# First batch and last output of a two-phase graph network: loads by row block, scores without the stacked copy, a shared last residual

### What does this kernel compute?

```python
h = relu(layernorm(x))                                    # x: 16 x 512 x 384, f32
q, k, v = (split_heads(h @ W + b) for W, b in ...)        # 12 heads of 32
s = q @ k.T / sqrt(32) + beta * adj                       # where adj > 0, else -9e15
x = x + merge_heads(softmax(s) @ v)                       # attention phase
h = relu(layernorm(x))
for wl, bl, ws, bs, wr, br, g, beta in two_layers:        # convolution phase
    delta = softmax(h @ h.T / sqrt(384)) * adj
    attn = delta / (delta.sum(-1) + 1e-10)
    ctx = (attn * upper) @ (h @ wl.T + bl) + diag(attn) * (h @ ws.T + bs) \
        + (attn * lower) @ (h @ wr.T + br)
    h = relu(layernorm(ctx) * g + beta)
x = x + h
```

### Which lines change?

The input of the first batch comes in four loads, one for each row block, and VectorE aggregates the statistics block by block. The small constants are loaded from ScalarE's queue. Fewer dummy matmuls run; the transposes of the first batch go row block by row block, and its projections wait for one chunk at a time. The splits of the second and third weight move behind the rectified features, and the third behind the first query part. The first four units take their scores straight from the projected rows, in four matmuls over 32 partitions each; two of them stand between the projections of v. In the last step the residuals are shared out: ScalarE rectifies and GpSimd adds row blocks 0 and 1, VectorE does blocks 2 and 3.

```diff
@@ -206,7 +207,7 @@
         Z_STEPS = [11, 12, 12, 13]
         HT_STEPS = [17, 18, 19]
         V_STEPS = [22, 23, 24, 33, 34, 36, 38, 39, 41, 42, 44, 46]
-        WARM_UP = [36, 12]
+        WARM_UP = [22, 6]
         T_LAG, PV_LAG, PV_EVERY = 3, 11, 8
         RING = 12
 
@@ -250,14 +251,10 @@
 
         @block.sync
         def _(sp):
-            sp.dma_start(x_norm[:, :, :], x_v[0]).then_inc(x_in, 16)
+            for r in range(R):
+                sp.dma_start(x_norm[:, r], x_v[0][:, r]).then_inc(x_row_in[r], 16)
             for m, w in enumerate((wq, wk, wv)):
                 sp.dma_start(w_raw[m], w.rearrange("(c p) n -> p c n", p=P)).then_inc(weights_in[m], 16)
-            for m, v in enumerate((bq, bk)):
-                sp.dma_start(bias_qk[:, m, :], v.rearrange("(t p) -> p t", p=P),
-                             allow_slow_non_contiguous=True).then_inc(consts_in, 16)
-            sp.dma_start(bias_v[:, :], bv.partition_broadcast(P)).then_inc(consts_in, 16)
-            sp.dma_start(neg_beta[:, :], beta.partition_broadcast(P)).then_inc(consts_in, 16)
             sp.dma_start(adj_raw[:, :, :], adj_v[0]).then_inc(adj_in, 16)
 
             def stack_group(b, par, t):
@@ -426,6 +423,15 @@
                 if ch == C - 1:
                     last.then_inc(v_mm, 1)
 
+            def unstacked_scores(n):
+
+                t, r, h = unit(n)
+                for k, (q, key) in enumerate(STACKED):
+                    last = nc.tensor.matmul(ps_scores[n % 2][:, :], qk_src[cols(h, HD), 0, q, cols(r)],
+                                            qk_src[cols(h, HD), 0, key, :],
+                                            start=(k == 0), stop=(k == len(STACKED) - 1))
+                last.then_inc(scores_mm, 1)
+
             def transpose_chunk(k):
 
                 m, ch = CHUNKS[k]
@@ -453,12 +459,17 @@
                     if cur:
 
                         t, r, h = unit(n)
-                        if r == 0:
+                        early = not prev and n < 2
+                        unstacked = not prev and n < HG
+                        if not unstacked and (r == 0 or (not prev and n < 2 * HG)):
                             pe.wait_ge(stack_in[t][h % HG], b * PER_HEAD + PER_HEAD)
-                        if prev or n >= 2:
+                        if not early:
                             pe.wait_ge(shifted, b * UN + n - 1)
-                        nc.tensor.matmul(ps_scores[n % 2][:, :], stack[:, h, 0, cols(r)], stack[:, h, 1, :],
-                                         start=True, stop=True).then_inc(scores_mm, 1)
+                        if unstacked and not early:
+                            unstacked_scores(n)
+                        elif not unstacked:
+                            nc.tensor.matmul(ps_scores[n % 2][:, :], stack[:, h, 0, cols(r)], stack[:, h, 1, :],
+                                             start=True, stop=True).then_inc(scores_mm, 1)
                     u = n - T_LAG
                     if (u >= 0 and cur) or (u < 0 and prev):
                         pe.wait_ge(exp_done, b * UN + u + 1)
@@ -546,22 +557,31 @@
             pe.wait_ge(ident_ready, 2)
             for n in range(WARM_UP[0]):
                 nc.tensor.matmul(ps_scores[n % 2][:, 0:P], ident[:, :], ident[:, :], start=True, stop=True)
-            pe.wait_ge(z_ready, R)
-            for ch in range(C):
-                transpose_h(0, ch)
+            for r in range(R):
+                pe.wait_ge(z_ready, r + 1)
+                for ch in range(C):
+                    last = nc.tensor.transpose(ps_mm[ch][:, cols(r)], z[:, r, cols(ch)], ident[:, :])
+                    if r == R - 1:
+                        last.then_inc(ht_mm, 1)
             for n in range(WARM_UP[1]):
                 nc.tensor.matmul(ps_scores[n % 2][:, 0:P], ident[:, :], ident[:, :], start=True, stop=True)
-            pe.wait_ge(h_hi_ready, C)
-            pe.wait_ge(h_lo_ready, C)
             for m in range(2):
                 pe.wait_ge(w_lo_ready, m + 1)
                 for ch in range(C):
+                    if m == 0:
+                        pe.wait_ge(h_hi_ready, ch + 1)
+                        pe.wait_ge(h_lo_ready, ch + 1)
                     project_qk(0, m, ch)
             pe.wait_ge(w_lo_ready, 3)
             for r in range(R):
                 v_bank_free(0, r)
                 for ch in range(C):
                     project_v(r, ch)
+                if r == 1:
+                    pe.wait_ge(qk_hi, 2)
+                    pe.wait_ge(qk_lo, 2)
+                    for n in range(2):
+                        unstacked_scores(n)
             walk(pe, body)
             pe.wait_ge(h_hi_ready, NB * C + C)
             pe.wait_ge(h_lo_ready, NB * C + C)
@@ -631,10 +651,16 @@
                 act.wait_ge(weights_in[m], 16)
                 act.activation(w_hi[:, m], w_raw[m], ACT.Copy, scale=W_SCALE[m]).then_inc(w_hi_ready, 1)
 
-            for m in range(3):
-                weights_hi(m)
+            for m, v in enumerate((bq, bk)):
+                act.dma_start(bias_qk[:, m, :], v.rearrange("(t p) -> p t", p=P),
+                              allow_slow_non_contiguous=True).then_inc(consts_in, 16)
+            act.dma_start(bias_v[:, :], bv.partition_broadcast(P)).then_inc(consts_in, 16)
+            act.dma_start(neg_beta[:, :], beta.partition_broadcast(P)).then_inc(consts_in, 16)
+            weights_hi(0)
             for ch in range(C):
                 relu_h(0, ch)
+            for m in (1, 2):
+                weights_hi(m)
             act.wait_ge(consts_ready, 2)
             for m in range(2):
                 move_qk(0, 0, 0, m, False)
@@ -647,9 +673,11 @@
                 if r == 0:
                     if last:
                         dve.wait_ge(hand_over.x1_loaded, R * 16)
-                    else:
-                        dve.wait_ge(x_in, c * 16 + 16)
+                    elif c > 0:
+                        dve.wait_ge(x_in, c * 16)
                     dve.wait_ge(aggr_done, c * R)
+                if c == 0:
+                    dve.wait_ge(x_row_in[r], 16)
                 x = next_x[:, r, 0:D] if last else x_norm[:, r]
                 nc.vector.bn_stats(bn[:, r, :], x).then_inc(stats_done, 1)
 
@@ -759,6 +787,8 @@
                             chunk_hi(CHUNK_STEPS.index(n - 1))
                         if n - 2 in NEXT_HT_STEPS:
                             split_h(NB, NEXT_HT_STEPS.index(n - 2))
+                    if not prev and n in (2, 3):
+                        move_v(0, 0, n, False)
                     if cur:
 
                         t, r, h = unit(n)
@@ -785,8 +815,8 @@
 
             for r in range(R):
                 stats(0, r)
-            for r in range(R):
                 aggregate(0, r)
+
             def weights_lo(m):
 
                 dve.wait_ge(w_hi_ready, m + 1)
@@ -799,15 +829,15 @@
             weights_lo(0)
             for ch in range(C):
                 split_h(0, ch)
-            weights_lo(1)
-            weights_lo(2)
             dve.wait_ge(consts_in, 64)
             nc.vector.tensor_scalar(bias_qk[:, 0, :], bias_qk[:, 0, :], QSCALE, None, ALU.mult).then_inc(consts_ready, 1)
             nc.vector.tensor_scalar(neg_beta[:, :], neg_beta[:, :], -1.0, None, ALU.mult).then_inc(consts_ready, 1)
             dve.wait_ge(consts_ready, 2)
-            for m in range(2):
-                split_qk(0, 0, 0, m)
-            for r in range(R):
+            weights_lo(1)
+            split_qk(0, 0, 0, 0)
+            weights_lo(2)
+            split_qk(0, 0, 0, 1)
+            for r in range(2):
                 move_v(0, 0, r, False)
             walk(dve, body)
 
@@ -968,7 +1001,10 @@
                         sp.sem_inc(settled_sp, 1)
                         load_adj(i * 2 + 2 + q, q)
                     for r in range(R):
-                        sp.wait_ge(y_done, i * 2 * R + q * R + r + 1)
+                        if not following and q == 1 and r >= SHARED_ROWS:
+                            sp.wait_ge(last_done, r - SHARED_ROWS + 1)
+                        else:
+                            sp.wait_ge(y_done, i * 2 * R + q * R + r + 1)
                         sp.sem_inc(settled_sp, 1)
                         sp.dma_start(out_v[i * 2 + q][:, r], y[:, r]).then_inc(stored, 16)
                         if following:
@@ -1046,6 +1082,11 @@
                 pool.tensor_tensor(rows[:, m, 1, r, :], full[:, k % 4, :],
                                    rows[:, m, 0, r, :].bitcast(F32), ALU.subtract).then_inc(rows_lo, 1)
 
+            def add_shared(r):
+
+                pool.wait_ge(y_rectified, r + 1)
+                pool.tensor_tensor(y[:, r], y[:, r], x1[1][:, r], ALU.add).then_inc(y_done, 1)
+
             def pair(i, leading, following):
                 for s in range(STEPS):
                     e, l, q = i * STEPS + s, s // 2, s % 2
@@ -1065,6 +1106,8 @@
                     split_rows(e, 7)
                     mask_diagonal(e, 3)
```

(30 more changed lines are left out.)

### What does the profiler show before the change?

How to read it: one execution, slowest core, us unless ns; L and a number is a source line. 1 busy time by engine, 2 the same in 40 slices (tenths; PEclk the granted TensorE clock), 3 DMA queues, 4 the chain that set the end, 5 groups by cost and what they waited for, 6 DMA issues and landing times.

```text
span 2366.0 us, 54639 instructions
## 1 busy us (share of the span) xinstructions
PE 2336.1 (99%) x19542; PEld 2152.2 (91%) x19542; DVE 1825.0 (77%) x4560; ACT 1402.4 (59%) x3181; POOL 922.2 (39%) x963
## 2 busy tenths in 40 slices
PE   9999999999999999997999999999999999999998
PEld 8888888888888888886999999999999999999998
DVE  6777887877777787776778778697786886877867
ACT  5889998898899899886343333333323333333232
POOL 3322333222322333210536454545454544544544
PEclk9999999999999999999999999999999999999999
DMA  6456665655556655662102010010110100201000
GB/s 188 112 142 157 166 155 142 164 136 130 132 142 163 166 149 148 153 164 90 45 19 72 1 63 28 19 53 20 37 54 19 45 28 19 72 1 63 28 1 27
DMA packets 123643, 207.77 MB, mean 88 GB/s; under 512 B 18416, under 2 KB 63984, under 8 KB 123376
## 3 DMA queue, kind: packets, MB, share of 16 engines
q1 hardware_dynamic: 122864, 203.23, 32.6%
q10 hardware_dynamic: 512, 1.05, 0.2%
HBM read 78.39 MB, written 25.17 MB: 44 GB/s over the span
## 4 chain that ended last, share of the span: by engine, by line
PE 49%; DVE 2%; issue 1%; ACT 0%; DVEq 0%; SPq 0%; DMA 0%; POOLq 0%; POOL 0%
PE b_ps_rows L1124 25%; PE b_ps_mixed L1157 12%; PE ps_scores_or_u L39 8%; PE b_ps_t L1141 2%; PE b_ps_t L1101 2%; DVE x_res_or_z L1286 1%; PE ps_scores_or_u L1116 1%; DVE x_or_mixed L1357 0%; DVE b_bn_m L1364 0%; DVE h_lo L1292 0%; DVE b_mv_m L1369 0%; PE b_ps_mixed L1087 0%; DVE z_or_y L1392 0%; DVE z_or_y L1399 0%; DVE adj_or_delta L1308 0%
## 5 line engine op out<-in xcount | busy, mean ns | idle before, releaser
L617 ACT ACTIVATE a_probs<-a_probs,a_neg_max 128x512 f32<-128x512 f32 x768 | 554.1, 723 | 56.2 <-DVE a_neg_max L774 43.4
L471 PE MATMUL a_ps_probs_t<-ident,a_probs 128*128 128x128 f32 x3072 | 462.4, 273 | 4.8 <-ACT a_probs_t L610 3.1
L471 PEld LDWEIGHTS a_ps_probs_t<-ident,a_probs 128*128 128x128 f32 x3072 | 370.4, 140 | 88.3 <-issue 17.4
L1046 POOL TENSOR_TENSOR b_rows<-b_full,b_rows 128x384 fp32r<-128x384 f32 x256 | 277.8, 1085 | 336.6 <-ACT b_rows L1223 336.6
L610 ACT ACTIVATE a_probs_t<-a_ps_probs_t 128x512 f32<-128x512 f32 x592 | 350.1, 591 | 65.2 <-PE a_ps_probs_t L471 64.8
L460 PE MATMUL ps_scores_or_u<-a_stack 128*128 128x512 f32 x768 | 337.8, 440 | 3.5 <-DMA a_stack<-a_qk_src 2.0
L774 DVE CUSTOM_DVE_ANT_0 a_probs<-ps_scores_or_u,neg_adj_or_x 128x512 f32<-128x512 f32 x384 | 261.1, 686 | 91.8 <-PE ps_scores_or_u L460 84.2
L1223 ACT ACTIVATE b_rows<-b_full 128x384 fp32r<-128x384 f32 x256 | 134.3, 524 | 320.7 <-DVE b_full L1339 319.9
L774 DVE CUSTOM_DVE_ANT_0 a_probs<-ps_scores_or_u,a_neg_adj_odd 128x512 f32<-128x512 f32 x384 | 260.9, 685 | 82.2 <-PE ps_scores_or_u L460 80.3
L394 POOL TENSOR_TENSOR x_or_mixed<-x_or_mixed,x_res_or_z 128x384 f32<-128x384 f32 x60 | 61.0, 1016 | 454.8 <-DVE x_or_mixed L725 454.8
L1157 PE MATMUL b_ps_mixed<-b_rows,b_at 128*128 128x384 f32 x1152 | 227.4, 341 | 0.2 <-DVE b_w_lo L1263 0.2
(11 more groups left out here) (140 smaller groups left out, 5428.6 us busy)
## 6 DMA issues: line engine op xcount, KB each, us to landing
a_stack<-a_qk_src SPq DMA_DIRECT2D x760, 128.0 KB, 2.6
adj_or_delta<-in_adj_dram SPq DMA_DIRECT2D x16, 1024.0 KB, 9.3
x_or_own<-in_x_dram SPq DMA_DIRECT2D x16, 768.0 KB, 6.9
x_res_or_z<-in_x_dram SPq DMA_DIRECT2D x16, 768.0 KB, 5.0
x_dram<-x_or_mixed SPq DMA_DIRECT2D x64, 192.0 KB, 2.5
out_dram<-z_or_y SPq DMA_DIRECT2D x64, 192.0 KB, 2.3
b_adj_even<-in_adj_dram SPq DMA_DIRECT2D x8, 1024.0 KB, 5.0
b_adj_odd<-in_adj_dram SPq DMA_DIRECT2D x8, 1024.0 KB, 7.1
```

The source lines that it names most:

```text
L471: last = nc.tensor.transpose(ps_probs_t[u % 2][:, cols(k)], probs[:, u % 4, cols(k)], ident[:, :])
L617: act.activation(probs[:, n % 4, :], probs[:, n % 4, :], ACT.Exp, scale=-1.0, bias=neg_max[:, n:n + 1], accum_out=row_sum[:, par, r, h:h + ...
L1046: pool.tensor_tensor(rows[:, m, 1, r, :], full[:, k % 4, :], rows[:, m, 0, r, :].bitcast(F32), ALU.subtract).then_inc(rows_lo, 1)
```

### What were the times without the change?

| what | value |
|---|---|
| time, median of 3 runs (lowest to highest) | 2369.76 us (2367.06 to 2370.54) |
| the profiled execution: its own time, its span | 2368.31 us, 2366.0 us |
| busy: TensorE, VectorE, ScalarE, GpSimd | 2336.1, 1825.0, 1402.4, 922.2 us |
| TensorE busy, 0 to 11, 11 to 22, 22 to 29, 29 to 40 us | 9.43, 11.00, 5.07, 10.84 us |
| granted TensorE clock in the same four stretches | 1.00, 1.00, 0.99, 0.69 |
| TensorE busy, VectorE busy in the last 16 us | 7.54, 11.90 us |

### What was expected?

TensorE was taken as busy throughout the middle, so only the first batch's start and the last's end could move. Start 2 + 2.9 = 4.9 us, with the end's 0.8 us, made 5.7 us less: 2364.0 us, within 2360.5 to 2368.

### Faster or slower?

The edit hardly moved the run time (-0.15%).

| | kernel before | changed kernel |
|---|---|---|
| median (lowest to highest) of 22 runs each | 2368.70 us (2366.97 to 2373.19) | 2365.53 us (2363.99 to 2367.58) |
| ratio, 95% interval | 1 | 0.9985 (0.9979 to 0.9991) |
| the profiled execution: its own time, its span | 2368.31, 2366.0 us | 2366.39, 2364.6 us |

The change is faster by 3.2 us of 2369, or 0.15%: the forecast direction, little over half of the forecast 5.7 us.

What follows compares the result with a forecast made beforehand.

Steps and rivals of the forecast that it cites:

- its start: Start of the first batch, up to unit 4's scores: gains 2 + 2.9 = 4.9 us.
- The direct scores: First four units on TensorE, without the wait for the stacked copy: 7.0 us in place of 9.85, 2.9 us less.
- The shared residuals: End of the last step: two of four residuals stay on VectorE, and the last store follows about 0.8 us earlier.
- The projections of v: Start of the first batch on TensorE: estimated to start 2 us earlier.
- Four loads: Input of the first batch: the last block's statistics on VectorE end perhaps 1.3 us earlier.
- The long warm-up: Start on TensorE: the projections of q and k no longer queue behind it; no separate size.
- The third weight's split: Start: the query split and the constants stand ahead of the third weight part, giving back some 1.4 us.
- The strongest way to no gain: Projections: thinner warm-up and weight waits lower the clock, giving back 4 to 5 us, for 2368.5 us; no change 0.38.

### Why was the prediction right in its direction and too large in its start?

The time moved because the first four units no longer wait for the stacked copy of queries and keys. From the first v projection to unit 4's scores the kernel before took 16.3 us, with waits for that copy and matmuls of 0.80 us at a low clock behind them; the changed kernel takes 13.5 us, without a wait and at full clock. Between 29 and 40 us the mean granted clock was 0.69, 0.69 and 0.84 in the three profiles whose units wait for the copy, and 1.00 in the five without. With the direct scores taken out of the change alone, that stretch took 15.4 us and 2.1 us of the change's 3.2 us went (2367.60 us against 2365.53); the rest was not to be told from the kernel before (ratio 0.9995, 0.9987 to 1.0004). Put alone into the kernel before, the direct scores gave 1.5 us (ratio 0.9992, 0.9984 to 1.0001, an interval that reaches 1). So the traces show the step, and the medians agree with it.

Step by step:

- **The direct scores were forecast at 2.9 us,** four short matmuls a unit in place of the wait for the copy and its slow matmuls. From the start of v, as two of the direct units stand inside it, they brought 16.29 - 13.52 = 2.8 us. Right, for the reason given: no wait for the copy, and no low clock after it.
- **The shared residuals were forecast at 0.8 us,** for two residuals fewer on VectorE. From the first row block of the last step to the end it took 15.4 us against 16.2, in the changed kernel and with this part alone. The size is right in part by luck: the residuals shrank by 0.94 us, the last shift took 0.74 us longer beside GpSimd's addition (1.35 us against 0.61), and the new order of the last step, which had no price, started the last row block 0.4 us sooner; the store after VectorE's end was 0.2 us shorter.
- **The projections of v were to start 2 us earlier. This is the step that failed.** They start at 21.34 us in the profile of the changed kernel, and at 19.91 and 20.03 us in two variants with the same loads (the scores from the stacked copy again; 36 first dummies again). The kernel before has 19.44 us, and 20.11 and 20.52 us with only the shared residuals or only the direct scores put in. The forecast 2 us are in none of these; what is left of the sum, 2.8 and 0.8 us, is 3.6 us against the measured 3.2.
- **What failed in it was the arrival of the input.** Four loads were priced at 1.3 us earlier statistics, as if the last block would land no later than the single load did. It landed at 8.81 us against 5.36, and the last statistics ended at 9.37 us against 7.30, 2.1 us later. The move of the constants to ScalarE's queue had no price in the sum: the two bias vectors are loaded element by element, as packets of 4 bytes, and they and a 192 KB broadcast ran beside the input's queue from the first microsecond. With the constants put back behind the weights the last block landed at 6.60 us, the last statistics ended at 7.16 us, v started at 18.21 us, unit 4 at 31.73 us instead of 34.86, and the median was 2363.89 us, 4.9 us under the kernel before. So even then the four loads alone brought the statistics 0.1 us, not 1.3. The remaining 6.60 against 5.36 us is the price of four loads instead of one; a single load beside the constants landed at 6.45 us.
- **The long warm-up was named as a hold on the projections of q and k, but had no price of its own.** In three executions with the head of the kernel before, v started 7.9 us after the end of the first 36 dummies (11.49, 12.17 and 12.57 us). The normalised rows were ready at 10.88, 11.12 and 10.94 us, and the transposes behind the dummies started at 11.34, 12.00 and 12.41 us: the warm-up held them by 0.5 to 1.5 us. The shorter warm-up does free them, and then the input's arrival holds them: v started 11.3 to 11.6 us after the last block where the clock stayed full, 12.5 us where it fell (all with four loads).
- **The third weight's split, now behind the query's, was to give back 1.4 us.** It is the last thing that v waits for: 0.65 us in the changed kernel, 0.23 to 0.85 us in the four variants with this order.
- **The strongest way to no gain that was named, a low clock in the projections, came earlier and smaller in the profiled execution:** the clock was low from 12.0 to about 15.4 us, after TensorE had idled 3.4 us, on the transposes (2.75 us instead of 1.71) and the second dummies, and the projections of q and k ran at 1.00. It cost about 1 us of v's start, not 4 to 5, and did not decide the sign. With 36 dummies in place of 22 the clock was full there and v started 1.3 us earlier, but the median was 2366.22 us, not below the changed kernel's 2365.53.

The forecast time, 2364.0 us, came nearer than the forecast gain by luck: it was counted from 2369.76 us, and the kernel before measured 2368.70 us beside the changed one.

The Trainium skill, in "DMA: Bandwidth & Descriptors", section "Issuing engines are not separate DMA queues", says that transfers started by different engines run on the same 16 DMA engines and interleave. The trace agrees: with 1088 packets of the constants on ScalarE's queue in the first 12 us, the last of the four input blocks on SyncE's queue landed at 8.81 us, and at 6.60 us with the constants behind the weights.

On the clock, "TensorE: Matmul & The Clock Gate" of the Trainium skill, section "What's actually happening", says that the throttled state is the default and activity releases it. Here the granted clock fell to half (0.50, the lower of its two levels, 1.2 GHz) after the idle 3.40 us and rose again during the second dummies, which agrees.

What stays open: why four loads of 192 KB land 1.2 us later than one of 768 KB with the constants out of the way. SyncE took 1.82 us to issue the four and 0.45 us to issue the one, so a late issue of the last is enough to explain it, but no run separated the issue from the transfers. Nor does a run tell the two element-wise vectors from the broadcast beside them. How many runs carry the low clock at 12 us is not known either: of the 22 runs of the changed kernel 10 have a mean granted clock of 0.998 and took 2363.99 to 2365.21 us, and 12 have 0.997 and took 2365.13 to 2367.58 us, but where in the span the clock fell is on record for the profiled one alone.

### What carries over to other kernels?

Small loads are not free because they are small: the constants, two vectors of them loaded element by element, put first on another queue, delayed the last of this kernel's input by 1.1 us (one load) to 2.2 us (four), and with the constants behind the weights v started 3.1 us earlier. Before splitting a load to start earlier, ask when its last part lands, since the inverse deviation here needs all four blocks. And when a warm-up fills a wait, look which of the two ends last: shortening it moves the limit to the data, and leaves the engine idle if the data is late.

### What did the runs show of the hardware?

The dummies ran at two rates while the granted clock read 1.00 throughout. In the changed kernel the windows of 1 us at 3 and 6 us show

```profile
3.00:4.00 1.00, 1.00 (x7) 1.00 (x6) 0.27 (x1) 1.00 (x1) 0.00 (x0) 1.00 1.14 208
...
6.00:7.00 1.00, 1.00 (x11) 1.00 (x11) 0.00 (x0) 0.00 (x0) 0.00 (x0) 1.00 0.75 243
```

7 and then 11 matmul records in a microsecond, two to each dummy. The moment of the rise differs between executions of one head: the 58 records after 4.72 us took 6.77 us in the kernel before, and 7.45 and 7.85 us in the two kernels with its head. That alone moves the start of v by up to 1.1 us from one profile to the next (19.44, 20.11, 20.52 us), a third of what this change brings.

The eight direct matmuls of units 0 and 1, which belong to two heads and so to two different groups of 32 partitions, took 1.21 us together, hardly longer than the four of unit 2 or of unit 3 alone (1.19 us each).

The same operation of VectorE on the same tiles, the shift of 128x384, took 1.35 us in place of 0.61 us where GpSimd added two tiles at the same time; this was so in the profiles of the changed kernel and of the kernel with the shared residuals alone. The mixing of the last row block, which reads one of its tiles from PSUM, kept its 0.61 us beside the first addition.

Single dips of the clock also fall elsewhere, and can take back what the start gained. The kernel with the constants back behind the weights was 4.0 us ahead of the kernel before through most of the attention phase (unit 4: 31.73 against 35.73), and only 2.6 us ahead at VectorE's first reduction of the convolution phase (1106.27 against 1108.91 us); one of its windows between has a granted clock of 0.83 and the kernel before 1.00:

```profile
1070.00:1080.00 10.00, 8.43 (x97) 6.42 (x95) 7.30 (x20) 7.03 (x19) 0.00 (x0) 0.83 0.01 2
```
